# Cross and feed-forward stages in one block, with the feed-forward's first links made during the last scores

## The edit

The blocks of the cross stage, of `setup_ffn` and of `ffn` become one. The drain steps are written out by hand: after the scores of the last batch each engine has one list in which links of batches 13 to 15 alternate with the first chunks of the feed-forward. The row scale is made twice: for batches 0 to 12 (`FIRST = 13`) during the last batch's scores, for 13 to 15 within feed-forward steps 2 to 6. The statistics of batches 0 to 11 move from the drain into the steps' slot 6. The feed-forward tiles lie over tiles of the cross stage, in PSUM (`Gb`, `Ub` over `Sm`, `Se`; `T2` over `XY`; `T1` over `Ab`; `Yb` over `Bb`) and in SBUF (for instance `g1`, `g2`, `hr`, `hg` over `Q1`, `K1`, `Q2`, `K2`), with waits for the last reader. Some semaphores are merged (`row_link`, `hidden_link`).

```diff
+FIRST = B - 3
-def cross(nc, t, dram):
+def cross_and_ffn(nc, t, dram, out):
...
+        Gb, Ub, Yb = (Sm[:, 0, :], Se[:, 0, :]), (Sm[:, 1, :], Se[:, 1, :]), Bb
...
 @block.tensor
-            steps(step)
+            def gate_up(b, c):
+                lo, hi = CHUNKS[c]
+                n = NC * b + c
+                wait(pe, xqT_ready, b + 1)
+                wait(pe, h_ready, n - 1)
+                if n == 0:
+                    wait(pe, w_clipped, len(PIECES))
+                    wait(pe, mx_ready, SLOTS * B)
+                if n == 1:
+                    wait(pe, ex_ready, SLOTS * B)
...
+            def rows_turned(b):
+                wait(pe, xq_ready, b + 1)
+                wait(pe, xqT_ready, b)
+                wait(pe, x_new, min(B, B - 2 + b))
...
+            for b in range(-3, B):
+                step(b)
+            for tiles in VALUE_TILES:
+                values(B - 1, tiles)
+            rows_turned(0)
+            gate_up(0, 0)
+            out_product(B - 2)
+            gate_up(0, 1)
+            last_product(B - 2)
+            rows_turned(1)
+            gate_up(0, 2)
+            out_product(B - 1)
+            gate_up(1, 0)
+            gate_up(1, 1)
+            last_product(B - 1)
+            gate_up(1, 2)
+            rows_turned(2)
+            hidden_turned(0)
+            for b in range(2, B + 2):
+                ffn_step(b)
 @block.scalar
-            steps(step)
+            for b in range(-3, B):
+                step(b)
+            rows_rounded(0)
+            values_copied(B - 1)
+            rows_copied(0)
+            logarithms(B - 1)
+            gated(B - 2)
+            reciprocals(B - 1)
+            rows_rounded(1)
+            act.preload_act_table(ACT.Silu)
+            ffn_step(0)
+            gated(B - 1)
+            for b in range(1, B + 2):
+                ffn_step(b)
 @block.gpsimd
+            def variance_root(n, to, lo, hi):
+                wait(pool, n_var, n)
+                pool.tensor_tensor(t[to][:, lo:hi], t["ve"][:, lo:hi], t["half"][:, 0:1].to_broadcast([P, hi - lo]), ALU.pow).then_inc(n_root, 1)
+            def ffn_step(b):
...
+                if b == 0:
+                    gated(B - 1)
...
+                if b == 3:
+                    variance_root(3, "r1", FIRST, B)
+                if b == 5:
+                    variance_root(4, "r2", FIRST, B)
-            steps(step)
+            for b in range(-3, B - 1):
+                step(b)
+            maxima_low(B - 1, 1)
+            variance_root(1, "r1", 0, FIRST)
+            variance_root(2, "r2", 0, FIRST)
+            gated(B - 3)
+            scaled(B - 2)
+            merged(B - 2)
+            row_factor(0)
+            gated(B - 2)
+            scaled(B - 1)
+            merged(B - 1)
+            row_factor(1)
+            for b in range(0, B + 2):
+                ffn_step(b)
 @block.vector
-                    if b >= B - 1 and s % 2 == 1:
...
+                    if s == 6 and real(b - 3):
+                        statistics(b - 3)
+            def ffn_step(b):
...
+                if b == 1:
+                    residual(B - 1)
+                    statistics(B - 1)
...
+                if b == 2:
+                    variances(FIRST, B)
+                if b == 4:
+                    variances_again(3, FIRST, B)
+                if b == 6:
+                    scales(4, FIRST, B)
+            for b in range(-3, B - 1):
+                step(b)
+            maxima_rest(B - 1, 1)
+            residual(B - 4)
+            statistics(B - 4)
+            variances(0, FIRST)
+            variances_again(1, 0, FIRST)
+            sums(B - 2)
+            scales(2, 0, FIRST)
+            rows_weighted(0)
+            rows_scale(0)
+            rows_quantised(0)
+            residual(B - 3)
+            rows_weighted(1)
+            rows_scale(1)
+            statistics(B - 3)
+            sums(B - 1)
+            rows_quantised(1)
+            rows_weighted(2)
+            residual(B - 2)
+            statistics(B - 2)
+            for b in range(0, B + 2):
+                ffn_step(b)
```

More of the change, by code:

```diff
@@ L858, in _ @@
             groups(dve, step)
+CHUNKS = [(c, min(F, c + 512)) for c in range(0, F, 512)]
+NC = len(CHUNKS)
+assert NC == 3
+FIRST = B - 3
 XH = 8
@@ L964, in cross @@
         Se = ctx.enter_context(nc.psum_tensor("Se", [P, 2, 512], F32))
+        with nc.psum_tensor("T2", [P, 2048], BF16) as T2:
+            pass
         XY = ctx.enter_context(nc.psum_tensor("XY", [P, 2, 512], F32))
+        with nc.psum_tensor("T1", [P, 1024], BF16) as T1:
+            pass
         Ab = ctx.enter_context(nc.psum_tensor("Ab", [P, 512], F32))
         Bb = ctx.enter_context(nc.psum_tensor("Bb", [P, 512], F32))
-        x1 = [sb(f"x1{i}", [P, D], F32) for i in range(2)]
-        Q, K, Vw, mx = t["Q"], t["K"], t["Vw"], t["mx"]
+        Gb, Ub, Yb = (Sm[:, 0, :], Se[:, 0, :]), (Sm[:, 1, :], Se[:, 1, :]), Bb
+        with ExitStack() as later:
+            silu = [sb(f"silu{i}", [P, 512], F32, later) for i in range(2)]
+            h, sq = sb("h", [P, F], F32, later), sb("sq", [P, 512], F32, later)
+        w_stage = [sb(f"w_stage{i}", [P, WIDEST], F32) for i in range(2)]
+        Q, K = [sb("Q0", [P, XH, D], BF16)], [sb("K0", [P, XH, D], BF16)]
+        with ExitStack() as later:
+            g1, g2 = sb("g1", [P, D], F32, later), sb("g2", [P, F], F32, later)
+            hr = sb("hr", [P, F], F32, later)
+            hg = [sb(f"hg{i}", [P, F], F32, later) for i in range(2)]
+            hq, hqT = sb("hq", [P, F], BF16, later), sb("hqT", [P, F], BF16, later)
+        for i in (1, 2):
+            Q.append(sb(f"Q{i}", [P, XH, D], BF16))
+            K.append(sb(f"K{i}", [P, XH, D], BF16))
+        with ExitStack() as later:
+            xg, xr = sb("xg", [P, D], F32, later), sb("xr", [P, D], F32, later)
+            xq, xqT = sb("xq", [P, D], BF16, later), [sb(f"xqT{i}", [P, D], BF16, later) for i in range(2)]
         qp, kp = sb("qp", [P, 3, D], BF16), sb("kp", [P, 3, D], BF16)
         qr, kr = sb("qr", [P, D], F32), sb("kr", [P, D], F32)
+        x1 = [sb(f"x1{i}", [P, D], F32) for i in range(2)]
+        Vw, mx = t["Vw"], t["mx"]
         mr = [sb(f"mr{i}", [32, TS], F32) for i in range(2)]
@@ L1007, in wait @@
                 eng.wait_ge(signal, count)
-        def steps(step):
-            for b in range(-3, B + 3):
-                step(b)
         @block.tensor
@@ L1080, in values, with out_product, last_product @@
                     mm.then_inc(pv_full, 1)
+            def out_product(b):
+                wait(pe, m_rest, min(2 * b + 6, 2 * B))
+                wait(pe, gate_ready, b)
+                wait(pe, oN_ready, b + 1)
+                pe.matmul(Bb[:, :], t["wout"][:, :], oN[:, :], start=True, stop=True).then_inc(out_full, 1)
+            def last_product(b):
+                wait(pe, v_ready, min(b + 4, B))
+                wait(pe, x_new, b)
+                wait(pe, y_ready, b + 1)
+                if b >= B - 2:
+                    wait(pe, xqT_ready, b - B + 3)
+                pe.matmul(Ab[:, :], t["wct"][:, :], gate[:, :], start=True, stop=True).then_inc(wct_full, 1)
             def step(b):
@@ L1097, in step @@
                     if s == 2 and real(b - 2):
[L1098 to L1101, removed]
+                        out_product(b - 2)
                     if s == 3 and real(b + 1):
@@ L1114, in step @@
                     if s == 7 and real(b - 2):
[L1115 to L1118, removed]
-            steps(step)
+                        last_product(b - 2)
+            def gate_up(b, c):
[8 more added lines that the diff above has]
+                    wait(pe, ex_ready, SLOTS * B)
+                for bank, at in ((Gb[n % 2], 0), (Ub[n % 2], F)):
+                    for k in range(KD):
+                        w = k * 2 * F + at
+                        mm = pe.matmul(bank[:, 0:hi - lo], xqT[b % 2][:, k * P:(k + 1) * P], t["gateQ"][:, w + lo:w + hi],
+                                       start=(k == 0), stop=(k == KD - 1))
+                mm.then_inc(gu_full, 1)
@@ new lines, in hidden_turned @@
+            def hidden_turned(b):
+                wait(pe, hq_ready, b + 1)
+                wait(pe, hqT_ready, b)
+                if b == 0:
+                    wait(pe, o_ready, B)
+                for k in range(KF):
+                    mm = pe.transpose(T2[:, k * P:(k + 1) * P], hq[:, k * P:(k + 1) * P], t["ident_b"][:, :])
+                mm.then_inc(t2_full, 1)
+            def rows_turned(b):
+                wait(pe, xq_ready, b + 1)
+                wait(pe, xqT_ready, b)
+                wait(pe, x_new, min(B, B - 2 + b))
+                for k in range(KD):
+                    mm = pe.transpose(T1[:, k * P:(k + 1) * P], xq[:, k * P:(k + 1) * P], t["ident_b"][:, :])
+                mm.then_inc(t1_full, 1)
@@ new lines, in down @@
+            def down(b):
+                wait(pe, hqT_ready, b + 1)
+                wait(pe, x_done, b)
```

(209 more changed lines are left out.)

239 lines of the change are left out of this document (40 added, 199 removed).

## The program it belongs to

```python
# x, ctx: (16, 128, 512) float32; one pre-norm decoder layer
x = x + attn(layernorm(x))                       # 16 heads, one key/value head, causal
x = x + xattn(layernorm(x), ctx)                 # 8 heads of 16, band of 64 on each side
x = x + ffn(layernorm(x))

def xattn(mask, encodings, ...):                 # tokens lie along the last axis (512)
    q, k, v = split(mask.T @ w_in.T + b_in)
    o = softmax(where(band, q @ k.T / 4, min)) @ v @ w_out.T + b_out
    return einsum('nit,io->not', relu(o.T) * encodings, w_ct) + b_ct

def bit_linear(x, w, g):                         # both operands quantised
    xn = x * rsqrt(mean(x * x) + 1e-5) * g       # the rms norm's scale comes on the layernorm's
    s = 127 / max(|xn|)                          # of each row
    wq = clip(round(w / mean(|w|)), -1, 1) * mean(|w|)
    return clip(round(xn * s), -128, 127) / s @ wq.T

def ffn(x, ...):                                 # 512 -> 2 x 1408 -> 512
    gate, up = split(bit_linear(x, gate_w, gate_norm_w))
    return bit_linear(gate * sigmoid(gate) * up, down_w, down_norm_w)
```

## The kernel as it stood

| | |
|---|---|
| time, median of 3 (lowest to highest) | 1161.15 us (1159.72 to 1161.8) |
| the profiled execution: its own time, its span | 1161.45 us, 1159.6 us |
| busy, share of the span: TensorE, VectorE, ScalarE, GpSimd | 89%, 68%, 57%, 52% |
| mean granted clock of TensorE | 0.951 |

### Profiler output for the unedited kernel

How to read it: one execution, slowest core, us unless ns; L and a number is a source line. 1 busy time by engine, 2 the same in 40 slices (tenths; PEclk the granted TensorE clock), 3 DMA queues, 4 the chain that set the end, 5 groups by cost and what they waited for, 6 DMA issues and landing times. The chain is left out here.

```text
span 1159.6 us, 25175 instructions
## 1 busy us (share of the span) xinstructions
PE 1031.3 (89%) x9604; PEld 774.1 (67%) x9604; DVE 788.0 (68%) x1440; ACT 665.4 (57%) x1204; POOL 601.7 (52%) x584
## 2 busy tenths in 40 slices
PE   6688999999999999999965489999999995389996
PEld 5567878888888888888853256667676762144443
DVE  6577767666666566667743377787877664499995
ACT  5645555445445454555652158676777664288885
POOL 3664657656567565766652523444535333355453
PEclk9899999999999999999986699999999996699999
DMA  9143544333243233232561768787877710000000
GB/s 345 45 164 127 215 155 151 116 143 133 86 148 145 74 145 110 109 146 103 218 218 25 163 159 179 190 185 175 184 186 150 156 40 20 34 19 29 37 29 37
DMA packets 51144, 147.67 MB, mean 127 GB/s; under 512 B 10448, under 2 KB 24272, under 8 KB 39760
## 3 DMA queue, kind: packets, MB, share of 16 engines
q1 hardware_dynamic: 42288, 86.93, 28.2%
q0 software_dynamic: 8064, 58.72, 13.7%
q10 hardware_dynamic: 672, 0.40, 0.1%
HBM read 120.46 MB, written 25.17 MB: 126 GB/s over the span
## 5 line engine op out<-in xcount | busy, mean ns | idle before, releaser
L1292 DVE TENSOR_REDUCE mx<-Sm 128x4 f32<-128x768 f32 x128 | 122.5, 957 | 83.5 <-PE Sm L1033 81.3
L282 PE MATMUL Qb<-a_xTh,WqH 128*128 128x256 f32 x512 | 147.4, 288 | 1.1 <-DVE a_vl L800 0.8
L283 PE MATMUL Qb<-a_xTl,WqH 128*128 128x256 f32 x512 | 146.6, 286 | 0.0
L284 PE MATMUL Qb<-a_xTh,WqL 128*128 128x256 f32 x512 | 146.4, 286 | 0.0
L627 POOL TENSOR_TENSOR a_pr<-a_pr_plain,a_ph 128x512 fp32r<-128x512 f32 x64 | 83.4, 1304 | 110.9 <-ACT a_ph L447 110.8
L740 DVE TENSOR_TENSOR a_turned<-Qb,sinS 64x512 f32<-64x512 f32 (+1 forms) x144 | 94.9, 659 | 65.4 <-PE Qb L284 47.9
L1131 ACT ACTIVATE x_ex<-Se 128x768 f32<-128x768 f32 x128 | 103.8, 811 | 59.7 <-PE Se L1033 59.6
L459 ACT ACTIVATE Lb<-Lb 128x512 f32<-128x512 f32 x64 | 37.2, 582 | 173.6 <-PE Ob L354 173.6
L609 POOL TENSOR_TENSOR a_ql<-a_rot,a_qh 128x512 fp32r<-128x512 f32 x64 | 84.1, 1319 | 100.0 <-ACT a_qh L467 99.9
L367 PE MATMUL Yb<-a_WoH,a_oH 128*128 128x512 f32 x256 | 103.9, 406 | 4.3 <-POOL a_oN L605 4.3
L282 PEld LDWEIGHTS Qb<-a_xTh,WqH 128*128 128x128 f32 x512 | 99.9, 195 | 4.9 <-DVE a_vl L800 1.9
(11 more groups left out here) (200 smaller groups left out, 2791.0 us busy)
## 6 DMA issues: line engine op xcount, KB each, us to landing
a_WoH<-wo_parts POOLq DMA_DIRECT2D x28, 1024.0 KB, 5.1
a_WoL<-wo_parts POOLq DMA_DIRECT2D x28, 1024.0 KB, 7.1
K<-k_parts SPq DMA_DIRECT2D x32, 256.0 KB, 7.6
q_parts<-x_qp SPq DMA_DIRECT2D x16, 384.0 KB, 2.9
k_parts<-x_kp SPq DMA_DIRECT2D x16, 384.0 KB, 3.4
Q<-q_parts SPq DMA_DIRECT2D x16, 384.0 KB, 5.3
a_w_stage<-in_gateT SPq DMA_DIRECT2D x8, 704.0 KB, 4.2
x_w_stage<-in_gateT SPq DMA_DIRECT2D x8, 704.0 KB, 5.2
```

What stands on the lines that cost most here:

```text
L282: pe.matmul(out, w_hi(k), xTh[:, k, :], start=(k == 0), stop=False)
L283: pe.matmul(out, w_hi(k), xTl[:, k, :], start=False, stop=False)
L284: mm = pe.matmul(out, w_lo(k), xTh[:, k, :], start=False, stop=(k == KD - 1))
L1292: dve.tensor_reduce(mx[:, half, at:at + 4].rearrange("p (j a) -> p j a", j=2), Sm[:, :, 0:2 * WIN].rearrange("p j (a c) -> p j a c", a=2), ...
```

## Timing with the edit

The kernel now needs 1.8% less time.

The changed kernel takes 1140.68 us (median of 4, 1140.24 to 1141.28), the kernel before 1161.47 us (4 runs of the same comparison): a ratio of 0.9824 (0.9812 to 0.9837), 1.8% faster.

A forecast was written before the change was run, and what follows sets the result against it. The prediction took a serial chain, not an engine, to bound the transition, with VectorE and TensorE 97% busy behind it. -24 us gained + 4 given back = -20, so 1141 us, 1135 to 1148 in 8 of 10 cases.

The forecast's parts named there:

- No engine bounds the transition; a chain does: Around the change, between the last batch's values (972.2 us) and first hidden chunk (1009.8 us), a chain sets the time.
- The first hidden chunk ends near 985.5 us, 24 us earlier: Start of the feed-forward: with the early scale of batches 0 to 12, this chunk ends near 985.5 instead of 1009.8 us.
- The silu was forecast done at 984: On ScalarE before the first hidden chunk: gate, exponentials, rows' rounding and table load to 983 us, then silu at 984.
- 4 us are given back in the feed-forward: Last two batches' links lie among full engines: VectorE gets 2.7 us again, TensorE two products and later transposes; 4 us in all.
- The links' products at half clock, 2.1 us each: On TensorE among the feed-forward's chunks: a product of 1.1 us, twice, takes 2.1 us at half clock.
- Twelve statistics moved into the score steps cost 0 to 2 us, near 0: Score steps, VectorE 67% and TensorE 97% busy: twelve statistics of 0.65 us add 0 to 2 us, most likely near 0.
- The way to slower, a clock that stays at 1.2 GHz into the feed-forward: Waits between chunks keep TensorE's clock low; four feed-forward batches cost 26 us, about 1167 us in all; slower had chance 0.04.

## Looking back

### Why the prediction was right

**The main cause.** The kernel is 20.8 us faster (1161.47 to 1140.68) because a serial chain of small operations between the cross and the feed-forward stage, in which all engines mostly waited, now runs where they had other work. Two parts of it were measured apart. The kernel in one block with all in the old order took as long as before (ratio 1.0002, 0.9988 to 1.0016). With the row scale of 13 batches made during the last scores, and with it the rows of batch 0 and most of the work on those of batch 1, the ratio was 0.9880 (0.9862 to 0.9899): 14.2 us, two thirds of the gain. Laying the first feed-forward chunks between the output products of the last two batches brought it to 0.9824 (0.9812 to 0.9837): the other 6.5 us. By the intervals each part is uncertain by nearly 3 us. No run tells the scale and the rows apart by the whole time; in the trace of the kernel in the old order the scale took 8.2 us of the stretch and the last statistics with the row work about 6.

**Point by point.**

- *No engine bounds the transition; a chain does.* Right. Before, the first hidden chunk started at 1009.05 us, 21.57 us behind the last residual, and two powers of 2.9 us with their links stood in that stretch. With them moved under the scores the stretch was 6.52 us, against 20.8 with all in line in one block.
- *The first hidden chunk ends near 985.5 us, 24 us earlier.* It ended at 985.25, 24.5 us earlier than 1009.80. That it came so close is partly luck, as two of the steps behind this number were off, in opposite directions. The silu was forecast done at 984 and was done at 981.4, since the output product of batch 14 and the chunks beside it ran near full clock (product 1.02 us; granted clock 0.94 from 970 to 980, so nearly always 2.4 GHz). And VectorE, which the prediction took to be free in time, started the hidden chunk 3.1 us behind the silu: two of its operations took 2.07 and 1.75 us instead of 0.43 and 0.75, because GpSimd's scaling and merging ran beside them. With these two GpSimd operations cut to a few columns the hidden chunk started 3.05 us earlier.
- *4 us are given back in the feed-forward.* Measured 3.1 us from batch 0 to batch 15 (132.4 instead of 129.3). The forecast put 2.7 us of it on VectorE, for the last residual, its statistics and the scale of the last three batches, and most of the rest on products at half clock. The scale of the last three batches is about 1 us: 0.75 by the trace of the kernel without it, 1.25 by that of the kernel which has it but no chunks between the links. About 2 us are in the first two steps, 19.19 us where they took 17.14 without the chunks between the links and 17.08 before. They are long because batch 15's links stand in them, as the timeline below shows.
- *The links' products at half clock, 2.1 us each.* Wrong: they took 1.02 to 1.20 us. The granted clock was 0.94, 0.83 and 0.92 in the three stretches of 10 us from 970, against 0.84, 0.50 and 0.50 before. It is the gate and up products in TensorE's idle time between the links that keep the clock up: with the early scale but without these chunks, the last batch's two products took 2.04 us each, at a granted clock of 0.50 from 980 to 990, as in the kernel before. This is not the same in every execution: in that of the kernel without the second scale one of the two took 1.91 us. In the kernel before, gate and up products of the first chunk ran at 1.2 GHz and took 3.6 us; the second chunk of the changed kernel took 1.89. Its third, at 985.4 us behind a wait of 1.0 us, took 2.72 us, where the same eight products take 1.46 later.
- *Twelve statistics moved into the score steps cost 0 to 2 us, near 0.* Right: the residual of batch 12 starts at 952.45 instead of 952.14, so 0.3 us in twelve steps. More than that can't be read from it, as the last values end at 972.2 and 972.4 us in these two traces and at 972.8 and 973.9 in the two others with all or part of the old order.
- *The way to slower, a clock that stays at 1.2 GHz into the feed-forward.* It did not come: the granted clock was 0.90 from 1000 to 1010 and 1.00 behind it.

The timeline of the changed kernel in its second feed-forward step shows where the give-back sits:

```profile
993.11 1.10 PE L1139 MATMUL Ab<-x_gate,wct 128*128 128x512 f32 x2 [0.55 <-POOL x_gate L1415]
997.11 0.75 DVE L1724 SCALAR_TENSOR_TENSOR x_h<-Sm,x_f,x_silu 128x512 f32<-128x512 f32 x1 [0.41 <-ACT x_silu L1336]
997.78 0.74 DVE L1621 SCALAR_TENSOR_TENSOR X<-Ab,bct,X 128x512 f32<-128x512 f32 x1
998.67 0.59 PE L1205 MATMUL T<-ident_b,x_xq 128*128 128x128 bf16 x4 [3.16 <-DVE X L1621]
999.29 0.60 ACT L1361 ACTIVATE x_xqT<-T 128x512 bf16<-128x512 bf16 x1 [2.21 <-PE T L1205]
1003.71 0.75 DVE L1724 SCALAR_TENSOR_TENSOR x_h<-Sm,x_f,x_silu 128x512 f32<-128x512 f32 x1 [0.31 <-ACT x_silu L1336]
```

The transposes of batch 2 write the PSUM bank `T1`, which is now `Ab`, and have to wait until VectorE has read the last product of batch 15 from it. That product was ready at 994.2, VectorE came to it at 997.78 behind its list, and TensorE stood idle for 3.16 us. The rounded rows of batch 2 had been ready since 989.0. The first hidden chunks of batches 1 and 2, on either side of it, are 10.91 us apart, for 9.13 before. That another bank for the transposes would give this back was not tried.

**What stays open.** In the kernel with GpSimd's two operations cut, the start won 3.05 us. By the medians over all runs 2.5 us of them stay, but with an uncertainty as large; in the traces 1.8 are left at batch 15 and 1.1 at the end. What the traced execution lost between batches 1 and 2 (11.79 us for 10.91) it lost by the clock and not by the shared bank: TensorE waited 3.16 us for the bank in both kernels, but the eight products of the chunk behind it took 3.62 us, at 1.2 GHz, where seven of them took 2.30 in the changed kernel and all eight 1.90 in the kernel without the second scale. Why the clock came back sooner in one execution than in the other, no run tells. The profiled executions also differ by 1 to 2 us in their last 18 us, so that differences of 1 us have to be read stretch by stretch.

### What to carry to other kernels

Between two stages look for the chain of small dependent operations and ask of each what it really depends on: a statistic over most of the batches can be made while the last ones are still in work, and a second, small one for the rest cost about 1 us here, where making the first one early, with the rows that need it, gained 14.2 us. Merging the stages into one block gained nothing by itself here (0.8 us of border in the trace), but it is what allows the order that does. Links of the old stage laid among the new one's products gained another 6.5 us; they kept TensorE's clock up here (products of 1.0 to 1.2 us instead of 2.04), and the price is in the buffers that the stages share, where the new stage then waits for the last reader of the old one.

### What the runs showed of the hardware

VectorE and GpSimd held each other up for whole operations. A rounding from float32 to bfloat16 with one input in SBUF (0.43 us alone) took 2.07 us beside GpSimd's scaling and ended 0.28 us after it; the weighting, with two inputs in SBUF (0.74 us alone), took 1.75 us beside the merge. A product of 13 columns on VectorE took 1.22 us instead of 0.17, beside GpSimd's gate:

```profile
960.73 1.27 POOL L1415 TENSOR_TENSOR x_gate<-x_gate,x_ctxb 128x512 f32<-128x512 f32 x1
960.81 1.22 DVE L1682 TENSOR_TENSOR scale<-r 128x13 f32<-128x13 f32 x1 [1.24 <-POOL r L1474]
```

It goes the other way too: GpSimd's factor of one column, 0.19 us alone, took 0.64 us and ended as the weighting did (983.26 and 983.22). A maximum over one input of 512 columns was not held: it took 0.68 us in the middle of two GpSimd products.

```profile
988.73 2.45 POOL L1455 TENSOR_TENSOR x_hg<-x_h,x_g 128x512 f32<-128x512 f32 x2 [1.99 <-DVE x_h L1724]
988.90 0.68 DVE L1731 TENSOR_REDUCE x_hparts<-x_hg 128x1 f32<-128x512 f32 x1
```

The Trainium skill, page "SBUF — State Buffer", section "SBUF: two separate sides", says that VectorE and GpSimd share a pair of SBUF ports under an exclusive lock, taken for the whole instruction by a GpSimd operation, and by a VectorE operation that runs in a two-port mode or, against a GpSimd operation that reads SBUF, has two inputs in SBUF; these rows agree with it.

GpSimd's power is dear by the column: 0.54 us for 1 column, 0.86 for 3, 1.66 for 8, 2.43 for 13 and 2.90 for 16, so 0.16 us for each further one ((2.90 - 0.54) / 15), where a product of 512 columns takes 1.27 us in all.
